# GpSimd adds each own step's outer product into the state in place; VectorE subtracts in one operation; the last hops and one turn are placed later; new order of the work

### Which function is being tuned?

```python
x = x + attn_a(layernorm(x))          # a linear recurrence with time mixing
x = x + ffn(layernorm(x))             # 8 experts: silu(x @ w_gate) * (x @ w_up) @ w_down, mixed by cw
x = x + attn_b(layernorm(x))          # the recurrence below, then norm, gate and an MLP
x = x + ffn(layernorm(x))             # the same experts once more
# attn_b, for every head (16 heads, N = 8):
def step(wkv, x):
    d, a, knt, rk, vt, rt = x
    tmp = jnp.einsum('bhj,bhjk->bhk', a * knt, wkv)
    wkv = d[..., None] * wkv - knt[..., None] * tmp[:, :, None, :] + vt[..., None] * rk[:, :, None, :]
    return (wkv, jnp.einsum('bhij,bhj->bhi', wkv, rt))
```

### What does the change do?

1. `added`: GpSimd adds the outer product into the previous step's local state in place, after `removed` (which reads that state) and after the previous `readout`; before, it wrote to a buffer of its own, after `change` of the previous step. `change` is then one subtraction over both halves (128x512 elements) in place of two (128x256 each).
2. `y0`: one multiplication over 2048 columns in place of four over 512; `through`: the four reductions become one, and `back_out` reorders while it adds.
3. Hop 28 and those behind it come after the last `spread` on TensorE, and `turned(2)` (VectorE turns the own moves) comes after the twelfth link of the late half.
4. New `WARM` counts, new `LEAD` priorities and new durations in `TIMES` for the planner, which together set a new order on every engine.

```diff
-        ("mid_T", 0): (11, None), ("mid_T", 1): (27, None), ("gate", 0): (1, None), ("blocks",): (30, None), ("back",): (57, None),
+        ("mid_T", 0): (13, None), ("mid_T", 1): (25, None), ("front", 2): (2, None), ("blocks",): (34, None), ("back",): (54, None),
...
-LEAD = {"add": 25, "carry": 1713, "carry_mul": -376, "change": -369, "decays": -416, "deposit_mul": 487, "down": 60, "expand": 1373,
...
+LEAD = {"add": -1692, "add_pool": 1054, "carry": -549, "chain": 598, "cut": -735, "down": 28, "experts": -943, "ffn_rstd": -295,
...
 READ = 2
+LATE_HOPS, LAST_MOVES = 28, 12
...
             op("dve", "summed", (s,), ("removed", s))
             op("dve", "scaled", (s,), ("summed", s), ("key_norms", q))
             op("pool", "outer", (s,), ("relay", q), *((("mid_out", QS - 1), ("mid_bias", QS - 1)) if s == 1 else ()))
-            op("pool", "added", (s,), ("outer", s), ("change", s - 1))
+            op("pool", "added", (s,), ("outer", s), ("removed", s), ("readout", s - 1))
             op("dve", "change", (s,), ("scaled", s), ("added", s))
         op("pool", "readout", (s,), ("change", s), ("relay_r",))
     for s in range(0, STEPS, READ):
...
 
 
 plan_all()
+OPS[("hop", LATE_HOPS)].earlier = [("spread", 3)]
+OPS[("turned", 2)].earlier = [("link", LATE, LAST_MOVES)]
 PLAN = Plan()
 PLAN.run()
 
...
-        added = early_wo[:].rearrange("p (b x) -> p b x", b=2)
+        carried_own = w0.rearrange("p j x -> p (j x)")
...
 
             def add_outer(s):
                 pool.wait_ge(*done("outer", s))
-                pool.wait_ge(*done("change", s - 1))
-                pool.tensor_tensor(added[:, s % 2].rearrange("p (h i k) -> p h i k", h=HL, i=N), state_in(s)[:, :, :, N:M2],
+                pool.wait_ge(*done("removed", s))
+                pool.wait_ge(*done("readout", s - 1))
+                pool.tensor_tensor(state_in(s)[:, :, :, N:M2], state_in(s)[:, :, :, N:M2],
                                    readout[:, s].rearrange("p (h i k) -> p h i k", h=HL, i=N), ALU.add).then_inc(S["added"], 1)
 
             def expand(g):
...
                     dve.wait_ge(*done("outer", s))
                     dve.tensor_tensor(new[:, :, :, 0:N], by_state(s_init[:])[:, :, :, 0:N], by_state(chg[:])[:, :, :, 0:N], ALU.subtract).then_inc(S["change"], 1)
                     return
-                step.inc(dve.tensor_tensor(new[:, :, :, 0:N], state_in(s)[:, :, :, 0:N], by_state(chg[:])[:, :, :, 0:N], ALU.subtract))
-                step.wait()
                 dve.wait_ge(*done("added", s))
-                dve.tensor_tensor(new[:, :, :, N:M2], added[:, s % 2].rearrange("p (h i k) -> p h i k", h=HL, i=N),
-                                  by_state(chg[:])[:, :, :, N:M2], ALU.subtract).then_inc(S["change"], 1)
+                dve.tensor_tensor(new, state_in(s), by_state(chg[:]), ALU.subtract).then_inc(S["change"], 1)
 
             def read(n):
                 first, last = n * READ, (n + 1) * READ
...
                 dve.wait_ge(*done("joined"))
 
                 dve.wait_ge(*done("read", STEPS // READ - 1))
-                for h in range(HL):
-                    r = own_reads[:, :, h * N:(h + 1) * N]
-                    step.inc(dve.tensor_tensor(big[:, h].rearrange("p (s j k) -> p s j k", s=STEPS, j=N),
-                                               w0[:, :, h * N:(h + 1) * N].unsqueeze(1).broadcast_to((P, STEPS, N, N)),
-                                               r.unsqueeze(2).broadcast_to((P, STEPS, N, N)), ALU.mult))
+                step.inc(dve.tensor_tensor(big[:].rearrange("p h x -> p (h x)").rearrange("p (s j x) -> p s j x", s=STEPS, j=N),
+                                           w0.unsqueeze(1).broadcast_to((P, STEPS, N, NC)),
+                                           own_reads[:].unsqueeze(2).broadcast_to((P, STEPS, N, NC)), ALU.mult))
                 step.wait()
                 dve.tensor_reduce(y0[:].rearrange("p h x -> p (h x)"), big[:].rearrange("p h (x k) -> p (h x) k", k=N), AX_X, ALU.add).then_inc(S["y0"], 1)
 
...
                 for h in range(HL):
                     trans = ring[:].rearrange("p s (h i m) -> p s h i m", h=HL, i=N)[:, :, h, :, 0:N]
                     step.inc(dve.tensor_tensor(big[:, h].rearrange("p (s i j) -> p s i j", s=STEPS, i=N), trans,
-                                               y0[:, h].rearrange("p (s j) -> p s j", j=N).unsqueeze(2).broadcast_to((P, STEPS, N, N)), ALU.mult))
-                step.wait()
-                for h in range(HL):
-                    ins = dve.tensor_reduce(o_lane[:].rearrange("p (s h i) -> p s h i", s=STEPS, h=HL)[:, :, h, :],
-                                            big[:, h].rearrange("p (s i j) -> p s i j", s=STEPS, i=N), AX_X, ALU.add)
-                    if h < HL - 1:
-                        step.inc(ins)
-                step.wait()
-                ins.then_inc(S["through"], 1)
+                                               y0[:].rearrange("p h x -> p (h x)").rearrange("p (s j h) -> p s j h", s=STEPS, j=N)[:, :, :, h].unsqueeze(2).broadcast_to((P, STEPS, N, N)), ALU.mult))
+                step.wait()
+                dve.tensor_reduce(carried_own, big[:].rearrange("p h (x j) -> p (h x) j", j=N), AX_X, ALU.add).then_inc(S["through"], 1)
 
             def back_out():
                 dve.wait_ge(*done("through"))
                 dve.wait_ge(*done("bonus"))
                 dve.wait_ge(*done("own_cum"))
-                step.inc(dve.tensor_tensor(o_lane[:], o_lane[:], local[:], ALU.add))
+                step.inc(dve.tensor_tensor(o_lane.rearrange("p (s h i) -> p s h i", s=STEPS, h=HL),
+                                           carried_own.rearrange("p (h s i) -> p s h i", h=HL, s=STEPS),
+                                           local.rearrange("p (s h i) -> p s h i", s=STEPS, h=HL), ALU.add))
                 step.wait()
                 step.inc(dve.transpose(o_ch[:], o_lane[:]))
                 step.wait()
```

More of the change, by code:

```diff
@@ L93 @@
          "carry_mul": 0.42, "deposit_mul": 0.62, "add": 0.605, "cut": 0.42, "cut_mul": 0.42, "add_pool": 0.72, "carry": 0.41, "value": 0.41,
-         "decays": 1.7, "squash": 1.6, "chain_in": 1.09, "w_high": 1.05, "gelu_low": 0.98, "weigh": 0.62, ("change", 0): 0.42, "change": 0.86,
+         "decays": 1.7, "squash": 1.6, "chain_in": 1.09, "w_high": 1.05, "gelu_low": 0.98, "weigh": 0.62, ("change", 0): 0.42, "change": 0.69,
          "added": 0.72, "summed": 1.02, "removed": 0.74, "exp": 0.46, "relay": 1.54, "key_norms": 1.47, "readout": 0.72, "combine": 1.19,
-         "remove": 1.31, "mix": 4.5, "outer": 0.62, ("scaled", 0): 0.45, "scaled": 0.68, "bh": 1.1, "through": 5.0, ("inner", 2): 1.11, "inner": 1.4,
-         "y0": 4.82, ("scan", 2): 0.8, "scan": 1.1, "rates": 1.09, "gelu_kv": 0.97, "ffn_low": 0.72, "log": 0.75, "mid_bias": 0.73, "gelu_table": 0.23,
+         "remove": 1.31, "mix": 4.5, "outer": 0.62, ("scaled", 0): 0.45, "scaled": 0.68, "bh": 1.1, "through": 4.8, ("inner", 2): 1.11, "inner": 1.4,
+         "y0": 4.5, ("scan", 2): 0.8, "scan": 1.1, "rates": 1.09, "gelu_kv": 0.97, "ffn_low": 0.72, "log": 0.75, "mid_bias": 0.73, "gelu_table": 0.23,
          "in_z": 0.7, "read": 0.67, "kh": 0.42, "vs": 0.42, "w_low_dve": 0.68, "w_low": 1.25, "constants": 2.4, "mid_add": 0.6, "turned": 1.1,
@@ L119 @@
 BANK, BEFORE = {}, {}
-WARM = {"start": (10, None), ("in", 0): (5, None), ("wo",): (6, None), ("in", 1): (1, None), ("in", 2): (3, None), ("in", 3): (2, None),
-        ("mid_T", 0): (11, None), ("mid_T", 1): (27, None), ("gate", 0): (1, None), ("blocks",): (30, None), ("back",): (57, None),
-        ("back_T",): (10, None), ("o_hid",): (4, None), ("o_out",): (3, None), ("ffn", 4): (12, None), ("route", 4): (3, None)}
+WARM = {"start": (10, None), ("in", 0): (5, None), ("wo",): (6, None), ("in", 2): (10, None), ("k", 0): (4, None),
+        ("mid_T", 0): (13, None), ("mid_T", 1): (25, None), ("front", 2): (2, None), ("blocks",): (34, None), ("back",): (54, None),
+        ("back_T",): (5, None), ("o_hid",): (2, None), ("o_out",): (1, None), ("ffn", 4): (12, None), ("route", 4): (3, None)}
 HOP, HOP_TO_POOL = 0.04, 0.082
@@ L134 @@
          "key_norms": [(0.42, 0), (0.2, 1), (0.39, 0), (0.46, 1)], "mix": [(0.57, 1), (0.53, 1), (0.53, 1), (0.62, 1)],
-         "inner": [(0.62, 1), (0.78, 0)], "bh": [(0.42, 1), (0.44, 1)], "change": [(0.41, 1), (0.45, 1)], "fin": [(0.37, 1), (0.42, 1)],
+         "inner": [(0.62, 1), (0.78, 0)], "bh": [(0.42, 1), (0.44, 1)], "fin": [(0.37, 1), (0.42, 1)],
          "masks": [(0.52, 0), (0.4, 1), (0.3, 1), (0.2, 1)], "unmix": [(0.22, 1), (0.19, 1)], "rstd": [(0.24, 1), (0.75, 1)],
@@ L150 @@
 LOAD = 1.38
-LEAD = {"add": 25, "carry": 1713, "carry_mul": -376, "change": -369, "decays": -416, "deposit_mul": 487, "down": 60, "expand": 1373,
[L153 to L158, removed]
[8 rows of a table removed]
-        ("op", "up", 68): 296, ("op", "w_low", 5, 0): -653, ("own", 1): 1076, ("prefix", 0): -315, ("restart", 1): 1853,
```

(11 more changed lines are left out.)

### Where does the old version spend its time?

How to read it: one execution, slowest core, us unless ns; L and a number is a source line. 1 busy time by engine, 2 the same in 40 slices (tenths; PEclk the granted TensorE clock), 3 DMA queues, 4 the chain that set the end, 5 groups by cost and what they waited for, 6 DMA issues and landing times. The chain is left out here.

```text
span 340.1 us, 6797 instructions; the slowest of 8 cores (338.4 to 340.1 us)
## 1 busy us (share of the span) xinstructions
PE 319.2 (94%) x2513; PEld 304.8 (90%) x2513; DVE 248.2 (73%) x631; ACT 149.9 (44%) x280; POOL 129.7 (38%) x183
## 2 busy tenths in 40 slices
PE   7798899999999999999999999999999199899996
PEld 7578899999999999999999899899989199789996
DVE  2797895436389897799999998887948787233533
ACT  1951431326987369932355943563232010352220
POOL 2498982001214577183434448677720001100000
PEclk9999999999999999999999999999979789999999
DMA  6996000000000000000000000000000000000000
GB/s 157 320 334 213 3 0 2 4 0 2 0 2 0 3 0 3 0 3 2 0 2 0 3 1 2 1 2 1 2 0 2 0 1 2 0 2 0 2 2 15
DMA packets 3776, 9.24 MB, mean 27 GB/s; under 512 B 672, under 2 KB 1312, under 8 KB 3616
## 3 DMA queue, kind: packets, MB, share of 16 engines
q1 hardware_dynamic: 3456, 8.54, 7.9%
q10 hardware_dynamic: 288, 0.28, 0.3%
HBM read 8.69 MB, written 0.13 MB: 26 GB/s over the span
## 5 line engine op out<-in xcount | busy, mean ns | idle before, releaser
L1288 PE MATMUL bank<-z_hi,w_lo 128*128 128x256 f32 x320 | 96.1, 300 | 1.5 <-ACT s_buf L1141 0.8
L1288 PE MATMUL bank<-z_lo,w_hi 128*128 128x256 f32 x320 | 89.8, 281 | 0.0
L1288 PE MATMUL bank<-z_hi,w_hi 128*128 128x256 f32 x320 | 89.7, 280 | 0.0
L1141 ACT ACTIVATE s_buf<-bank 128x512 f32<-128x512 f32 x80 | 47.2, 600 | 85.3 <-DVE h_buf L1730 50.0
L1288 PE MATMUL bank<-w_down,h_buf 128*128 128x128 f32 x640 | 82.1, 276 | 0.4 <-DVE h_buf L1730 0.2
L1288 PEld LDWEIGHTS bank<-w_down,h_buf 128*128 128x128 f32 x640 | 76.5, 191 | 1.6 <-DVE h_buf L1730 1.2
L1730 DVE TENSOR_TENSOR h_buf<-s_buf,bank 128x512 f32<-128x512 f32 x80 | 53.1, 680 | 21.3 <-PE bank L1288 13.4
L1288 PEld LDWEIGHTS bank<-z_hi,w_lo 128*128 128x128 f32 x320 | 60.5, 189 | 2.5 <-ACT s_buf L1141 1.2
L1288 PEld LDWEIGHTS bank<-z_hi,w_hi 128*128 128x128 f32 x320 | 60.5, 189 | 0.2
L1288 PEld LDWEIGHTS bank<-z_lo,w_hi 128*128 128x128 f32 x320 | 60.3, 188 | 0.0
L1288 PE MATMUL bank<-ident 128*128 128x128 f32 x420 | 56.1, 286 | 1.6 <-POOL early L952 1.6
(11 more groups left out here) (244 smaller groups left out, 525.3 us busy)
## 6 DMA issues: line engine op xcount, KB each, us to landing
ring<-in_gate_up SPq DMA_DIRECT2D x4, 512.0 KB, 8.6
w_down<-in_down SPq DMA_DIRECT2D x8, 256.0 KB, 10.9
pack<-in_pack SPq DMA_DIRECT2D x1, 1164.5 KB, 17.3
lanes<-in_gate_up SPq DMA_DIRECT2D x2, 512.0 KB, 11.9
x<-in_x SPq DMA_DIRECT2D x4, 128.0 KB, 6.0
fields<-in_gate_up SPq DMA_DIRECT2D x1, 512.0 KB, 14.0
work<-in_gate_up SPq DMA_DIRECT2D x1, 512.0 KB, 15.4
keep<-in_mask SPq DMA_DIRECT2D x1, 384.0 KB, 17.6
```

The costliest lines, as they stand in the source:

```text
L1141: act.activation(s_buf[:, g % 2, :], bank("gate", g)[:], ACT.Silu).then_inc(S["silu"], 1)
L1288: return pe.matmul(dst, lhs, rhs, start=start, stop=stop, **kw)
```

### What were the times without the change?

| what | value |
|---|---|
| time, median of 3 runs | 342.92 us (342.3 to 343.92) |
| time of the profiled execution | 341.91 us |
| its span, slowest core (core 3) | 340.1 us; all cores 338.4 to 340.1 |
| mean granted clock of TensorE | 0.984 of full on core 3 |
| busy over the span | TensorE 94%, VectorE 73%, ScalarE 44%, GpSimd 38% |

### What did the forecast say?

It took full TensorE and VectorE stretches, then one chain from the prefix steps' end to the last expert pass, as the bound. Terms -2.2 + 0.5 - 0.4 - 0.6 = -2.7 gave 340.2 us, range 337.7 to 343.2.

### Faster or slower?

New time over old: 1.0195, so slower.

The kernel took 349.99 us (median of 4 runs, 349.68 to 350.10) against 343.22 us before: ratio 1.0195, interval 1.0171 to 1.0218. It is slower by 6.8 us. The profiled execution took 350.10 us.

The account below looks back on a forecast made before the run.

Parts of the forecast that it names:

- The new order adds chance on both sides: Whole kernel: the experts' new order could help or hurt; no term in the sum, 2 to 3 us if slower.
- The spreads start up to 2.5 us sooner, -2.2: TensorE after the turned prefix state: spreads no longer wait for last hops and a gather; 2.2 of 2.5 us counted.
- The half clock behind the spreads holds up what follows: Late hops at half clock end after the links, delaying onto_own: 2 us, 344.8 with the order's loss; slower's chance 0.13.
- `turned(2)` among the links costs 0.5: VectorE's late links: this turn of 0.55 us, earlier hidden in a wait, now stands in a gapless stretch: +0.5 us.
- `y0` and `through` give 0.4: VectorE: `y0` products in one pass, 2.50 to 2.29 us, -0.2; one reduction of `through`, likewise -0.2.
- The own steps give 0.6: One subtraction of about 738 ns for 490 + 426, seven times: 1.2 us of VectorE, 0.6 counted as TensorE is full.

Follow-up runs that it names:

- the old reads: The changed kernel in its own order, with products and reductions of `y0` and `through`, and `back_out`, put back to their earlier form: 347.10 us, ratio 1.0155.

### Why was the prediction wrong?

The forecast was 340.2 us, 2.7 us faster; the kernel took 349.99 us, a ratio of 1.0195 (1.0171 to 1.0218). The main cause is that the new plan leaves TensorE too thinly loaded in three places, so that its granted clock falls to half there on many cores, and the time is that of the worst core. With matmuls without use put into these three places alone, order and operations kept, the ratio fell from 1.0195 to 1.0040 (1.0011 to 1.0069): 5.3 us of 6.7. With the old plan and all new operations it was 0.9999 (0.9976 to 1.0023).

The three places, by cores of one execution that had the fall and cores that had not:

- 35 to 45 us. The kernel before put 27 such matmuls ahead of the second mid transpose and one ahead of the first gate; the new plan has 25 and none. Five cores show 0.62 to 0.92 in this stretch, and their last front's transpose (VectorE's last turn of the prefix fields, ahead of the last prefix steps) starts at 229.6 to 230.8 us; the three without a fall are at 227.5 to 228.5 us, the kernel before at 226.8 to 227.8. That is 2.4 us. In the traces of the kernel after and of three variants that leave this place alone 16 of 32 cores fell here; with 27 matmuls, three ahead of the first expert transpose and four ahead of the gate, none of eight.
- 240 to 260 us. The feeds between the hops ended just ahead of hop 20, at 242.5 us (before: behind hop 26, at 246.3 us). On core 3 the clock is 0.50 from 250 to 260 us, and hops 22 to 26, with the gathers between them, come every 1.74 us; on a core at full clock they come every 1.01 us. Spreads start 5.18 us after their operand and last 4.80 us; on a core at full clock, 0.48 and 3.73 us. That is 5.8 us at the end of the spreads. By the first transposition behind the links (`blocks_T`) it is 4.5 us, as the core at full clock falls behind the spreads. With 19 matmuls without use among the hops, seven of eight cores kept the full clock here.
- 295 to 305 us. Ten, 4 and 3 matmuls ahead of the back transpose, `o_hid` and `o_out` (the matmuls of the MLP behind `back_turn`) became 5, 2 and 1. On six cores the clock falls in these matmuls, and `back_turn` to the route takes 14.85 in place of 12.86 us: 2.0 us. Filling the 2.1 us wait ahead of `back_turn` did not cure it: six of eight cores still fell. The old counts did, together with the other two places: none of eight.

The Trainium skill, "TensorE: Matmul & The Clock Gate", Part 1, says that the clock's state depends on recent activity as the chip samples it on its own time, so that the same kernel can behave otherwise from run to run. The traces agree: core 1 of this kernel took 347.3, 339.6, 348.3 and 342.9 us in four executions, and the best core of any, 339.6 us at clock 0.990, is as fast as the kernel before. Yet in each of the four the slowest core stood at 347.9 to 348.3 us with clock 0.961, and the four times lie within 0.5 us of each other: among eight cores one met the bad case each time.

Step by step:

- "The new order adds chance on both sides", counted as zero. This is the step that failed. The kernel lost 6.8 us, and 5.3 of them came back by matmuls without use in the three places. The prediction named the half clock only for hops behind the spreads, and gave 2 us to it and 2 to 3 to the order, 344.8 us together; it set neither the new counts of idle matmuls (those ahead of the mid transpose and the gate stood in the diff) nor the places of the feeds against the rows of the clock.
- The spreads start up to 2.5 us sooner, -2.2. The mechanism was right, on the old order: with only the late hops added to the kernel before, the wait fell from 1.82 to 0.05 us and the kernel took 0.9915 (0.9880 to 0.9950) of its time, 2.9 us less. The 2.5 us were read from the slowest core, which ran the last hop, the gather and a part of the spreads at half clock; the seven others waited 1.82 us. In the new plan the two constraints change nothing: without them the planner gives the same order on every engine, with hop 27 and those behind it after the spreads. There the wait was 0.48 us on the two cores at full clock and 4.3 to 5.2 us on the six others, whose hops ahead of the spreads run at half clock.
- The half clock behind the spreads holds up what follows, named as a way to slower with 2 us for the hops. It came, by another instruction: not the hops but the 34 matmuls without use behind them run into the end of the links at half clock. With the three places filled this cost 1.4 us on four of eight cores.
- `turned(2)` among the links costs 0.5: measured about 0.5 us with the late hops alone on the kernel before.
- `y0` and `through` give 0.4. The pieces named were right (2.50 to 2.29 and 2.46 to 2.29 us), but the products of `through` were overlooked: they now read `y0` with a step of four elements and take 4.11 us for 2.50. Net +1.2 us of VectorE. With the old plan the cost does not show in the time; undone in the new one it gave 1.2 us back ahead of `back_turn`, and the ratio was 1.0155 (1.0140 to 1.0170). The Trainium skill, "Vector Engine (DVE) Microarchitecture Reference", section 5.2, under "The SBUF access granule: adjacent pairs", says that an operand read in single words, not in runs of two or more adjacent ones, slows the stream; for one source that jumps 4 KiB at every element it has 1.73 ns per column against 1.054. The trace agrees in direction and about in size: 4.11 to 2.50 is 1.64, here with a step of four words and over whole instructions.
- The own steps give 0.6. The subtraction shrank by 0.23 us seven times, a little more than sized. With the old plan and all new operations the last front's transpose starts 0.7 us sooner in the mean of eight cores of one execution (226.7 for 227.4 us), about what was counted; but the ratio, 0.9999, is known to 0.8 us either way and neither shows nor excludes it.

Left open: the 0.4% that stays with all three places filled. In the mean of eight cores of one execution each, the last front's transpose starts 0.8 us later than in the kernel before, 0.5 us more pass from there to the turned state, and the way from the spreads to `blocks_T` is 1.0 us longer, which the stage behind it gives back. How much of it a better fill would take was not tried. Two of ten executions of that kernel still took 351 us, each with one core at clock 0.961. Falls outside the three places do occur: with only the 19 matmuls among the hops one core fell from 230 to 251 us, which cost it 6.9 us, and with only the old reads one fell from 233 to 244 us, at 3.5 us. The new plan with the old operations was not run.

### What carries over to other kernels?

Where a schedule keeps TensorE's clock up with matmuls without use, a new order and new counts must be read against the clock of every thin stretch, on every core: a stretch that was safe may have lost its margin, and on eight cores the time is the unluckiest core's. Compare cores of one execution first; same program, different clock shows what the clock is worth without another run. And a change bundled with a new search should be timed on the old order too: here the one useful part (the late hops, which alone give the kernel before a ratio of 0.9915) was hidden by the search that came with it.

### What did the runs show of the hardware?

- The clock falls independently on each core of one execution: in the kernel after, cores of the same die ran at 0.961 and 0.975 and ended 4.9 us apart.
- More idle matmuls are not always better: with 12 more ahead of `back_turn` the kernel took 354.49 us for 349.99 (ratio 1.0371 for 1.0195), and its slowest core had a clock of 0.952. No trace shows where.
- 34 idle matmuls take 7.84 us at full clock and 9.98 to 10.42 us where the clock is at half for the first part of them; on four cores this held the chain up by about 1.4 us.
- Four VectorE products of 512 columns each take 2.50 us with both operands read in runs of adjacent elements, and 4.11 us when one is read with a step of four.
- GpSimd's addition over 256 columns took 1172 to 1198 ns in the 40 own steps of the kernel before (on all eight cores) in which it started beside VectorE's first product (128x512), and 720 to 747 ns in the 16 in which it did not. In the kernel after it always starts behind that product and takes 718 to 739 ns in all 56, beside a reduction or another operation.
